# Scores of two heads in three passes of 64 rows on two row groups, instead of two passes of 128 rows per head

## The chip, the core and the metric

The kernel is one program on one NeuronCore of a Trainium2 chip. The metric is the device time of one execution in microseconds (us), median of several runs. The engines are TensorE (PE, with its weight loads shown apart as PEld), VectorE (DVE), ScalarE (ACT), GpSimd (POOL) and SyncE (SP, which issues DMAs). Each runs its own instruction list in order, and they meet through semaphores. PSUM has eight banks of 128 partitions x 512 fp32 words; TensorE writes there, and DVE and ACT read from there.

## The reference, cut to what matters

One transformer layer on x of shape (16, 512, 128): attention with 16 query heads and 4 key/value heads of width 64, then a mixture of experts. Each of the two is preceded by a layer norm and its result is normalised and added to x. The part that the change touches is the scores:

```python
q = _lora_proj(x, Wq, qA, qB).reshape(b, s, NQ, HD).transpose(0, 2, 1, 3)    # NQ = 16, HD = 64
k = _lora_proj(x, Wk, kA, kB).reshape(b, s, NKV, HD).transpose(0, 2, 1, 3)   # NKV = 4
q = _rope(q, cos_h, sin_h)
k = _rope(k, cos_h, sin_h)
k = jnp.repeat(k, rep, axis=1)                                               # 4 query heads share a key head
attn = jax.nn.softmax(jnp.einsum('bhqd,bhkd->bhqk', q, k) * ATTN_SCALE, axis=-1)
out = jnp.einsum('bhqk,bhkd->bhqd', attn, v)
```

All is fp32. The kernel gets near fp32 accuracy on TensorE by splitting an operand into a high part (rounded to fp32r) and a low part (the rest), and multiplying the parts in fast fp32r passes.

## The kernel before, in words

**Attention** runs over 16 batches of 64 units. A unit is one head and one tile of 128 queries against all 512 keys. Units u and u+1 with u even are the two heads of a pair at the same query tile (`unit`, L311). A unit goes through:

- `scores` (PE, L1150): two fp32r matmuls, moving 512 keys, into one PSUM bank (L1164, L1165). The stationary operand is `q_stack`: high part of q on partitions 0 to 63, low part on 64 to 127. `k_stack` holds the high part of k on both halves (first matmul), and the low part on both halves (second). So all four products of the parts are summed.
- `maxima` (DVE, L840): the negated row maximum.
- `exp` (ACT, L612): the exponential with the row sum.
- `turn_probs` (PE, L1172): four 128x128 transposes into one of two banks `ps_turned`.
- `copy_turned` (ACT, L622): copies them to SBUF.
- `attend` (PE, L1183): probabilities by v. At odd slots four fp32 matmuls of one group of four units, as eight instructions of 64 columns, the two heads on the two column halves of the array.

**The order** is written out by hand. Slot u of PE holds `turn_probs(u)`, `scores(u+3)`, then at odd u the attends of the group before, then whatever else belongs there. Slot u of DVE begins with `maxima(u+3)`; slot u of ACT is `exp(u+2)`, `copy_turned(u)`, then the rest. The scores go to three banks `ps_scores` in turn (`bank_of`), the last unit of a batch to `ps_prep`.

**Beside the units**, the slots of a batch carry the preparation of the next batch and the finish of the one before:

- From slot 10 on, every even slot has one job (`do_job`): 12 projections of q, k, v (`proj`: PE L1141 to L1143, DVE `rope_products` L804 to L809, POOL `rotate` L514) and 12 `turn`s: PE transposes to `ps_prep` (L1147), ACT copies the high part (`stack_hi`, L600 for q, L604 for k), DVE makes the low part (`stack_lo`, L822 for q, L827 for k). `proj(n+1)` stands one job ahead of `turn(n)`, so past the first they alternate: turn(n) is at slot 14 + 4n. n = 0, 3, 6, 9 (slots 14, 26, 38, 50) are k, the others are q; turn(11), a q, is at slot 58. All jobs use the one bank `ps_prep`, so each job of PE waits until the job before has been read: a projection waits for `stacked`, which `stack_lo` of the turn before it raises (`wait_prep_free`, L1120).
- Slots 1 to 7: layer norm of the next batch's x, its transpose by PE at slot 6 (L1117), `x_hi` on ACT (L589) and `x_lo` on DVE (L794) at slot 7.
- Finish of the batch before: `inverse_rows` on PE at slot 1 (L1194), `inverse_hi` on ACT (L633) and `inverse_lo` on DVE (L850) at slot 2; at slots 3 to 10 one `spread_inverse` on PE (L1204, a matmul over 48 rows) and one `scale_out` on DVE (L855), each waiting for the other; at slots 9 to 16 `out_hi` on DVE (L861) and `out_low` on POOL (L521); at slots 11 to 18 one `project` on PE (L1210 to L1212).
- The scores of unit 63 go to `ps_prep` and so wait, at slot 60, until all 12 turns of the next batch are stacked.

**Experts** follow for the last 700 us and are not touched.

Of the kernel before, what the change touches and what calls it, by code (L numbers as in the profile page):

```python
# [33 lines left out]
P = 128  # L34
# [32 lines left out]
def layer_program(nc, ctx, args, x1_dram, out):  # L67
# [18 lines left out]
    def sb(name, shape, dt=F32):  # L86
        return ctx.enter_context(nc.sbuf_tensor(name, shape, dt))
# [11 lines left out]

    q_stack, k_stack, at_stack = [], [], []  # L100
    for i in range(2):
        at_stack.append(next_tensor())
        q_stack.append(sb(f"q_stack{i}", [P, NQ, S], F32R))
        k_stack.append(sb(f"k_stack{i}", [P, NKV, 2, S], F32R))
# [206 lines left out]
    def unit(u):  # L311
        g = u // 4
        pair, half = g // 2, g % 2
        qt = 2 * half + u % 4 // 2
        return pair * 2 + u % 2, qt
# [8 lines left out]
    def before_in_bank(u):  # L324

        return u - 4 if u < 3 else u - 3
# [259 lines left out]
    def _(act):  # L586
# [4 lines left out]
        def stack_hi(c, j, n):  # L591
            tt, col = tile_and_columns(n)
            cols = slice(tt * P, tt * P + P)
            act.wait_ge(prep_pe, c.nth(PREP_PE, 1 + j + 1))
            bank = prep_bank(c, ("turn", n))
            for s in range(2):
                rows = slice(s * HD, s * HD + HD)
                if col < 2:
                    src = bank[rows, :].rearrange("p (h t) -> p h t", h=4)
                    last = nc.scalar.activation(q_stack[c.parity][0:HD, 8 * col + s:8 * col + 8:2, cols], src, ACT.Copy)  # L600
                else:
                    src = bank[rows, 0:2 * P].rearrange("p (h t) -> p h t", h=2)
                    for d in range(2):
                        last = nc.scalar.activation(k_stack[c.parity][d * HD:d * HD + HD, s:NKV:2, 0, cols], src, ACT.Copy)  # L604
                last.then_inc(stacked_hi, 1)

# [160 lines left out]
    def _(dve):  # L767
# [44 lines left out]
        def stack_lo(c, n):  # L812
            tt, col = tile_and_columns(n)
            cols = slice(tt * P, tt * P + P)
            bank = prep_bank(c, ("turn", n))
            for s in range(2):
                dve.wait_ge(stacked_hi, c.nth(2 * PROJ, 2 * n + s + 1))
                rows = slice(s * HD, s * HD + HD)
                if col < 2:
                    heads = q_stack[c.parity][:, 8 * col + s:8 * col + 8:2, cols]  # L820
                    src = bank[rows, :].rearrange("p (h t) -> p h t", h=4)
                    last = nc.vector.tensor_tensor(heads[HD:2 * HD], src, heads[0:HD].bitcast(F32), ALU.subtract)  # L822
                else:
                    src = bank[rows, 0:2 * P].rearrange("p (h t) -> p h t", h=2)
                    for d in range(2):
                        heads = k_stack[c.parity][d * HD:d * HD + HD, s:NKV:2, :, cols]
                        last = nc.vector.tensor_tensor(heads[:, :, 1, :], src, heads[:, :, 0, :].bitcast(F32), ALU.subtract)  # L827
            last.then_inc(stacked, 1)
# [184 lines left out]
        def slot(b, left=0, first=False):  # L1013
            for u in range(UNITS):
                if u + 3 < UNITS:
                    maxima(b, u + 3)
                elif left:
                    maxima(b.plus(1), u + 3 - UNITS)
                if left and u == PREP_STATS:
# [55 lines left out]
        for n in range(PROJ + 2):  # L1075
            if n < PROJ:
                rope_products(c, job_of["proj", n], n)
            if n >= 2:
# [5 lines left out]
                                wo_hi[:].rearrange("p (a c) d -> p a (c d)", a=2).bitcast(F32), ALU.subtract).then_inc(set_dve, 1)  # L1084
        for u in range(3):
            maxima(c, u)
# [20 lines left out]
    def _(pe):  # L1107
# [42 lines left out]
        def scores(b, u, left=1):  # L1150
            head, qt = unit(u)
            if u == 0:
                pe.wait_ge(stacked, b.nth(PROJ, PROJ))
            before = before_in_bank(u) + 1
            if u == UNITS - 1:
                if left:
                    pe.wait_ge(stacked, b.nth(PROJ, 2 * PROJ))
                else:
                    pe.wait_ge(route_dve, ROUTE)
            elif b.has(UNITS, before):  # L1160
                pe.wait_ge(exped, b.nth(UNITS, before))
            out = bank_of(u)
            q = q_stack[b.parity][:, head, qt * P:(qt + 1) * P]
            mm(out[:], q, k_stack[b.parity][:, head // 4, 0, :], start=True, stop=False)  # L1164
            mm(out[:], q, k_stack[b.parity][:, head // 4, 1, :], start=False, stop=True).then_inc(scored, 1)  # L1165

# [111 lines left out]
        def slot(b, left=0, first=False):  # L1278
            for u in range(UNITS):
                turn_probs(b, u)  # L1280
                if u + 3 < UNITS:
                    scores(b, u + 3, left)
                elif left:
                    scores(b.plus(1), u + 3 - UNITS)
                if u >= 4 or not first:
# [60 lines left out]
        for j, job in enumerate(jobs):  # L1346
# [7 lines left out]
            do_job(c, j, job)  # L1354
        for u in range(3):
            scores(c, u)
        pe.wait_ge(set_dve, 9)
# [62 lines left out]
```

## Time and profile before

| | us |
|---|---|
| three runs | 2671.06, 2676.8, 2679.74; median 2676.8 |
| profiled execution, first to last instruction (its own time is known by this span alone) | 2685.1 |
| PE busy | 2538.3 (95%) |
| ACT busy | 2069.4 (77%) |
| DVE busy | 1961.7 (73%) |
| POOL busy | 911.2 (34%) |
| scores, L1164 and L1165: busy PE | 480.8 and 398.3, 1008 matmuls each beside the 16 in `ps_prep` |
| transposes of probabilities, L1172 | 644.0 |
| attends, L1183 | 556.3 |

How to read it: busy time is the union of an engine's instructions, and a matmul counts from its issue to the end of its pipeline, so the next has begun long before. What a matmul really occupies is the step from it to the next one in the chain of waits. A line of that chain is: start, us, engine, what is written, line of the kernel, count.

### The profile page before, as it was taken

How to read it: one execution, taken by the hardware profiler on the slowest of the kernel's cores; microseconds unless marked ns; L12 is line 12 of the kernel's file. 1: busy time of each engine (PE TensorE's matmuls, PEld its weight loads, DVE VectorE, ACT ScalarE, POOL GpSimd, SP SyncE). 2: the span in 40 equal slices, each digit the busy share in tenths (PEclk: the TensorE clock that was granted, in tenths of full speed). 3: DMA queues.
4: the chain of work that ended last, by engine and by line, in shares of the span. 5: the costliest groups of instructions: out<-in, count | busy, mean ns of one | idle time of the engine just before them, and what ended most of it. 6: DMA issues, size and time to landing. Idle time of an engine off the chain costs nothing.

```text
span 2685.1 us, 50444 instructions
## 1 busy us (share of the span) xinstructions
PE 2538.3 (95%) x14782; PEld 1774.5 (66%) x14782; DVE 1961.7 (73%) x3810; ACT 2069.4 (77%) x4491; POOL 911.2 (34%) x969
## 2 busy tenths in 40 slices
PE   7899999999999999999999999999998888888887
PEld 5666666666666666666666666666656667666666
DVE  4778777777878777777878777777766667676765
ACT  2797888979788887979788887979756666666666
POOL 1113132221313122121313222131236666666666
PEclk9899999999999999999999999999989999999999
DMA  1000000000000000000000000001000000000000
GB/s 37 5 1 13 9 5 9 5 10 5 9 10 9 9 5 10 5 9 6 13 9 5 10 5 9 9 1 44 17 9 13 17 19 23 12 23 16 20 20 20
DMA packets 58841, 32.81 MB, mean 12 GB/s; under 512 B 3830, under 2 KB 57892, under 8 KB 58588
## 3 DMA queue, kind: packets, MB, share of 16 engines
q1 hardware_dynamic: 56796, 28.38, 3.8%
q8 instruction: 122, 2.00, 0.3%
q10 hardware_dynamic: 1792, 1.36, 0.2%
q14 instruction: 131, 1.07, 0.1%
HBM read 21.34 MB, written 8.39 MB: 11 GB/s over the span
## 4 chain that ended last, share of the span: by engine, by line
PE 71%; issue 11%; DVE 7%; ACT 5%; POOL 3%; DVEq 2%; POOLq 0%; ACTq 0%; DMA 0%; SPq 0%
PE ps_turned L1172 17%; PE ps_out L1183 16%; PE ps_scores L1165 7%; PE ps_scores L1164 7%; POOL gated_lo L528 2%; DVE neg_max L840 2%; PE ps_prep L1147 2%; PE ps_post L1204 2%; PE ps_post L1210 2%; ACT probs L612 2%; PE ps_prep L1142 1%; PE ps_prep L1141 1%; PE ps_prep L1143 1%; PE ps_post L1211 1%; PE ps_post L1212 1%
## 5 line engine op out<-in xcount | busy, mean ns | idle before, releaser
L840 DVE TENSOR_REDUCE neg_max<-ps_scores 128x1 f32<-128x512 f32 x1008 | 689.2, 688 | 319.4 <-PE ps_scores L1165 309.1
L612 ACT ACTIVATE probs<-ps_scores,neg_max 128x512 f32<-128x512 f32 x1008 | 696.3, 691 | 183.6 <-DVE neg_max L840 161.6
L622 ACT ACTIVATE probs_t<-ps_turned 128x512 f32<-128x512 f32 x1024 | 611.7, 597 | 66.2 <-PE ps_turned L1172 64.5
L1172 PE MATMUL ps_turned<-ident,probs 128*128 128x128 f32 x4096 | 644.0, 280 | 11.8 <-issue 6.4
L1172 PEld LDWEIGHTS ps_turned<-ident,probs 128*128 128x128 f32 x4096 | 464.8, 141 | 237.8 <-issue 149.3
L1183 PE MATMUL ps_out<-probs_t,v_sb 128*64 128x256 f32 x4096 | 556.3, 392 | 0.2
L528 POOL TENSOR_TENSOR gated_lo<-gated,gated_hi 128x512 fp32r<-128x512 f32 x320 | 419.5, 1321 | 216.9 <-ACT gated_hi L663 200.9
L1164 PE MATMUL ps_scores<-k_stack,q_stack 128*128 128x512 f32 x1008 | 480.8, 477 | 2.1 <-DVE q_stack L822 2.1
L1183 PEld LDWEIGHTS ps_out<-probs_t,v_sb 128*64 128x64 f32 x4096 | 249.0, 136 | 259.8 <-issue 157.9
L514 POOL TENSOR_TENSOR rope_c<-rope_c,rope_s 128x256 f32<-128x256 f32 (+1 forms) x192 | 127.7, 665 | 828.0 <-DVE rope_s L809 828.0
L1165 PE MATMUL ps_scores<-k_stack,q_stack 128*128 128x512 f32 x1008 | 398.3, 395 | 0.0
L521 POOL TENSOR_TENSOR o_lo<-o_t,o_hi 128x512 fp32r<-128x512 f32 x128 | 164.2, 1283 | 333.1 <-DVE o_hi L861 320.5
L654 ACT ACTIVATE hidden<-ps_scores,bias_cols 128x512 f32<-128x512 f32 x256 | 176.0, 688 | 109.8 <-PE ps_scores L1255 102.7
L663 ACT ACTIVATE gated_hi<-gated 128x512 fp32r<-128x512 f32 x320 | 199.5, 624 | 36.5 <-DVE gated L960 35.0
L822 DVE TENSOR_TENSOR q_stack<-ps_prep,q_stack 64x512 fp32r<-64x512 f32 x240 | 165.5, 689 | 55.5 <-ACT q_stack L600 53.8
L612 ACT ACTIVATION_READ_ACCUMULATOR probs<-ps_scores,neg_max 128x1 f32 x1008 | 202.5, 201 | 0.0
L1165 PEld LDWEIGHTS ps_scores<-k_stack,q_stack 128*128 128x128 f32 x1008 | 194.4, 193 | 0.2
L1164 PEld LDWEIGHTS ps_scores<-k_stack,q_stack 128*128 128x128 f32 x1008 | 192.3, 191 | 2.7 <-DVE q_stack L822 2.5
L960 DVE TENSOR_TENSOR gated<-hidden,ps_scores 128x512 f32<-128x512 f32 x96 | 65.7, 684 | 145.5 <-ACT hidden L654 145.5
L600 ACT ACTIVATE q_stack<-ps_prep 64x512 fp32r<-64x512 f32 x240 | 141.9, 591 | 20.9 <-PE ps_prep L1147 17.8
L505 POOL TENSOR_TENSOR rstd<-mean_var,eps 128x4 f32<-128x4 f32 x64 | 12.8, 201 | 363.8 <-DVE mean_var L773 363.8
L960 DVE TENSOR_TENSOR gated<-hidden,ps_turned 128x512 f32<-128x512 f32 x160 | 107.9, 675 | 31.2 <-ACT hidden L654 30.1
(185 smaller groups left out, 3989.5 us busy)
## 6 DMA issues: line engine op xcount, KB each, us to landing
x_in<-in_L_attn_x_dram SPq DMA_DIRECT2D x16, 256.0 KB, 3.1
x_again<-in_L_attn_x_dram SPq DMA_DIRECT2D x16, 256.0 KB, 3.2
x_after_attention<-x SPq DMA_DIRECT2D x16, 256.0 KB, 2.3
x_in<-x_after_attention SPq DMA_DIRECT2D x16, 256.0 KB, 2.9
xe_again<-x_after_attention SPq DMA_DIRECT2D x16, 256.0 KB, 3.1
out_dram<-out_sb SPq DMA_DIRECT2D x16, 256.0 KB, 2.3
probs_t<-in_L_attn_Wq_dram ACTq DMA_DIRECT2D x1, 512.0 KB
probs_t<-in_L_attn_Wo_dram ACTq DMA_DIRECT2D x1, 512.0 KB, 8.0
```

Source lines behind the costliest of these rows:

```text
L528: nc.gpsimd.tensor_tensor(gated_lo[:, c % RING, :], gated[:, c % RING, :], gated_hi[:, c % RING, :].bitcast(F32), ALU.subtract).then_inc(g ...
L612: nc.scalar.activation(probs[:, u % 4, :], bank_of(u)[:], ACT.Exp, bias=neg_max[:, u % 4:u % 4 + 1], accum_out=sums[b.parity][:, qt, head: ...
L622: nc.scalar.activation(probs_t[g % 2][:, u % 2, :, qo:qo + P], ps_turned[u % 2][:].rearrange("p (k q) -> p k q", k=4), ACT.Copy).then_inc( ...
L654: nc.scalar.activation(dst[:, c % RING, :], ps_hidden[c % 2][:], ACT.Silu, bias=bias_cols[:, c:c + 1]).then_inc(activated, 1)
L663: nc.scalar.activation(gated_hi[:, c % RING, :], gated[:, c % RING, :], ACT.Copy).then_inc(gated_hi_done, 1)
L822: last = nc.vector.tensor_tensor(heads[HD:2 * HD], src, heads[0:HD].bitcast(F32), ALU.subtract)
L840: nc.vector.reduce_max(neg_max[:, u % 4:u % 4 + 1], bank_of(u)[:], AX_X, negate=True).then_inc(maxed, 1)
L960: nc.vector.tensor_tensor(gated[:, c % RING, :], hidden[:, c % RING, :], ps_weight[c % 3][:], ALU.mult).then_inc(weighted, 1)
L1164: mm(out[:], q, k_stack[b.parity][:, head // 4, 0, :], start=True, stop=False)
L1165: mm(out[:], q, k_stack[b.parity][:, head // 4, 1, :], start=False, stop=True).then_inc(scored, 1)
L1172: last = turn(ps_turned[u % 2][:, k * P:(k + 1) * P], probs[:, u % 4, k * P:(k + 1) * P], ident[:])
L1183: last = mm(ps_out[HD * j:HD * j + HD, half * 256:half * 256 + 256], v_sb[b.parity][:, k, kv * HD:(kv + 1) * HD], probs_t[g % 2][:, j, k, ...
```

## The change

The scores of a pair of units are issued together, as three terms of two matmuls each: q high by k high, q low by k high, q high by k low. The product of the two low parts is no longer computed. Each matmul has 64 rows: the even head's operands lie on partitions 0 to 63, the odd head's on 64 to 127, and the two write to different banks. `q_stack` becomes `q_pair`, which holds the even heads on the lower and the odd heads on the upper half, high and low parts in different columns. So the high part of q is made from a transposed bank by one ACT copy and the low part by one DVE subtraction of 128 partitions, where there were two of 64 each; for k the four copies and four subtractions stay, but DVE waits once, for all four copies, where it waited for the first two and then for the other two.

The order changes too: at even u PE issues the scores of u+2 and u+3 ahead of `turn_probs(u)`, and DVE takes the maxima of both; at odd u there are no scores. Both units' scores wait until the bank of the second is free, that is for `exp(u)`. Ahead of the first slot there are two units of scores where there were three.

```diff
--- before.py
+++ after.py
@@ -97,10 +97,10 @@
 
         return (nc.sbuf_base + 31) // 32 * 32
 
-    q_stack, k_stack, at_stack = [], [], []
+    q_pair, k_stack, at_stack = [], [], []
     for i in range(2):
         at_stack.append(next_tensor())
-        q_stack.append(sb(f"q_stack{i}", [P, NQ, S], F32R))
+        q_pair.append(sb(f"q_pair{i}", [P, 2, PAIRS, S], F32R))
         k_stack.append(sb(f"k_stack{i}", [P, NKV, 2, S], F32R))
     at_wqkv = next_tensor()
     wqkv_hi = sb("wqkv_hi", [P, QKV], F32R)
@@ -593,16 +593,15 @@
             cols = slice(tt * P, tt * P + P)
             act.wait_ge(prep_pe, c.nth(PREP_PE, 1 + j + 1))
             bank = prep_bank(c, ("turn", n))
-            for s in range(2):
-                rows = slice(s * HD, s * HD + HD)
-                if col < 2:
-                    src = bank[rows, :].rearrange("p (h t) -> p h t", h=4)
-                    last = nc.scalar.activation(q_stack[c.parity][0:HD, 8 * col + s:8 * col + 8:2, cols], src, ACT.Copy)
-                else:
-                    src = bank[rows, 0:2 * P].rearrange("p (h t) -> p h t", h=2)
+            if col < 2:
+                last = nc.scalar.activation(q_pair[c.parity][:, 0, 4 * col:4 * col + 4, cols],
+                                            bank[:].rearrange("p (h t) -> p h t", h=4), ACT.Copy)
+            else:
+                for s in range(2):
+                    src = bank[s * HD:s * HD + HD, 0:2 * P].rearrange("p (h t) -> p h t", h=2)
                     for d in range(2):
                         last = nc.scalar.activation(k_stack[c.parity][d * HD:d * HD + HD, s:NKV:2, 0, cols], src, ACT.Copy)
-                last.then_inc(stacked_hi, 1)
+            last.then_inc(stacked_hi, 1)
 
         def exp(b, u):
             head, qt = unit(u)
@@ -813,15 +812,14 @@
             tt, col = tile_and_columns(n)
             cols = slice(tt * P, tt * P + P)
             bank = prep_bank(c, ("turn", n))
-            for s in range(2):
-                dve.wait_ge(stacked_hi, c.nth(2 * PROJ, 2 * n + s + 1))
-                rows = slice(s * HD, s * HD + HD)
-                if col < 2:
-                    heads = q_stack[c.parity][:, 8 * col + s:8 * col + 8:2, cols]
-                    src = bank[rows, :].rearrange("p (h t) -> p h t", h=4)
-                    last = nc.vector.tensor_tensor(heads[HD:2 * HD], src, heads[0:HD].bitcast(F32), ALU.subtract)
-                else:
-                    src = bank[rows, 0:2 * P].rearrange("p (h t) -> p h t", h=2)
+            dve.wait_ge(stacked_hi, c.nth(PROJ, n + 1))
+            if col < 2:
+                pairs = slice(4 * col, 4 * col + 4)
+                last = nc.vector.tensor_tensor(q_pair[c.parity][:, 1, pairs, cols], bank[:].rearrange("p (h t) -> p h t", h=4),
+                                               q_pair[c.parity][:, 0, pairs, cols].bitcast(F32), ALU.subtract)
+            else:
+                for s in range(2):
+                    src = bank[s * HD:s * HD + HD, 0:2 * P].rearrange("p (h t) -> p h t", h=2)
                     for d in range(2):
                         heads = k_stack[c.parity][d * HD:d * HD + HD, s:NKV:2, :, cols]
                         last = nc.vector.tensor_tensor(heads[:, :, 1, :], src, heads[:, :, 0, :].bitcast(F32), ALU.subtract)
@@ -1012,10 +1010,12 @@
 
         def slot(b, left=0, first=False):
             for u in range(UNITS):
-                if u + 3 < UNITS:
-                    maxima(b, u + 3)
-                elif left:
-                    maxima(b.plus(1), u + 3 - UNITS)
+                if u % 2 == 0:
+                    for v in (u + 2, u + 3):
+                        if v < UNITS:
+                            maxima(b, v)
+                        elif left:
+                            maxima(b.plus(1), v - UNITS)
                 if left and u == PREP_STATS:
                     norm_x(b.plus(1))
                 if left and u == PREP_NORM:
@@ -1082,7 +1082,7 @@
         dve.wait_ge(set_dve, 8)
         nc.vector.tensor_tensor(wo_lo[:].rearrange("p (a c) d -> p a (c d)", a=2), wo_fold,
                                 wo_hi[:].rearrange("p (a c) d -> p a (c d)", a=2).bitcast(F32), ALU.subtract).then_inc(set_dve, 1)
-        for u in range(3):
+        for u in range(2):
             maxima(c, u)
         slots(dve, slot)
         a = Batch(NB - 1)
@@ -1148,21 +1148,26 @@
                 last.then_inc(prep_pe, 1)
 
         def scores(b, u, left=1):
-            head, qt = unit(u)
+
+            pair, qt = unit(u)[0] // 2, unit(u)[1]
             if u == 0:
                 pe.wait_ge(stacked, b.nth(PROJ, PROJ))
-            before = before_in_bank(u) + 1
-            if u == UNITS - 1:
+            if u == UNITS - 2:
                 if left:
                     pe.wait_ge(stacked, b.nth(PROJ, 2 * PROJ))
                 else:
                     pe.wait_ge(route_dve, ROUTE)
-            elif b.has(UNITS, before):
-                pe.wait_ge(exped, b.nth(UNITS, before))
-            out = bank_of(u)
-            q = q_stack[b.parity][:, head, qt * P:(qt + 1) * P]
-            mm(out[:], q, k_stack[b.parity][:, head // 4, 0, :], start=True, stop=False)
-            mm(out[:], q, k_stack[b.parity][:, head // 4, 1, :], start=False, stop=True).then_inc(scored, 1)
+                pe.wait_ge(exped, b.nth(UNITS, before_in_bank(u) + 1))
+            elif b.has(UNITS, before_in_bank(u + 1) + 1):
+                pe.wait_ge(exped, b.nth(UNITS, before_in_bank(u + 1) + 1))
+            q, k = q_pair[b.parity], k_stack[b.parity]
+            for term, (of_q, of_k) in enumerate(((0, 0), (1, 0), (0, 1))):
+                for odd in range(2):
+                    rows = slice(odd * HD, odd * HD + HD)
+                    last = mm(bank_of(u + odd)[:], q[rows, of_q, pair, qt * P:(qt + 1) * P], k[rows, pair // 2, of_k, :],
+                              start=(term == 0), stop=(term == 2))
+                    if term == 2:
+                        last.then_inc(scored, 1)
 
         def turn_probs(b, u):
             pe.wait_ge(exped, b.nth(UNITS, u + 1))
@@ -1277,11 +1282,12 @@
 
         def slot(b, left=0, first=False):
             for u in range(UNITS):
+                if u % 2 == 0:
+                    if u + 2 < UNITS:
+                        scores(b, u + 2, left)
+                    elif left:
+                        scores(b.plus(1), 0)
                 turn_probs(b, u)
-                if u + 3 < UNITS:
-                    scores(b, u + 3, left)
-                elif left:
-                    scores(b.plus(1), u + 3 - UNITS)
                 if u >= 4 or not first:
                     for k in ATTEND_AT.get(u % 4, ()):
                         attend(b if u >= 4 else b.plus(-1), (u // 4 - 1) % GROUPS, k)
@@ -1352,8 +1358,7 @@
                     last = mm(out, oa_raw[:, o * P:(o + 1) * P], lora_b[:, OCH, :], start=False, stop=True)
                 last.then_inc(set_pe, 1)
             do_job(c, j, job)
-        for u in range(3):
-            scores(c, u)
+        scores(c, 0)
         pe.wait_ge(set_dve, 9)
         slots(pe, slot)
         a = Batch(NB - 1)
```

## Rows read from the trace of the kernel before

**Rows 1.** Busy time by stretch, one whole batch (start:end, length, busy us)
```profile
551.90:671.20 119.30, 119.06 (x761) 80.25 (x762) 91.76 (x168) 100.61 (x235) 28.31 (x36) 1.00 0.03 8
```
**Rows 2.** The page's chain that ended last, by engine
```profile
PE 71%; issue 11%; DVE 7%; ACT 5%; POOL 3%; DVEq 2%; POOLq 0%; ACTq 0%; DMA 0%; SPq 0%
```
**Rows 3.** Chain in order of time, slots 26 and 27 (a k turn at 26)
```profile
606.30 0.59 PE ps_turned L1172 x4
606.89 0.23 PE ps_scores L1164
607.12 0.24 PE ps_scores L1165
607.36 0.22 PE ps_prep L1147 x2
607.57 0.44 PE ps_turned L1172 x4
...
608.48 1.01 PE ps_out L1183 x8
```
**Rows 4.** The same chain where `spread_inverse` and `project` stand
```profile
683.41 0.42 PE ps_post L1204
683.83 0.59 PE ps_turned L1172 x4
...
685.90 0.43 PE ps_post L1204
...
694.52 0.43 PE ps_post L1210
```
**Rows 5.** Timeline of the attends of slot 27, first two and first four instructions
```profile
608.41 0.44 PE L1183 MATMUL ps_out<-probs_t,v_sb 128*64 128x256 f32 x2
608.41 0.65 PE L1183 MATMUL ps_out<-probs_t,v_sb 128*64 128x256 f32 x4
```
**Rows 6.** Timeline around the k turn of slot 26
```profile
606.23 0.66 PE L1172 MATMUL ps_turned<-ident,probs 128*128 128x128 f32 x4
606.34 0.69 ACT L612 ACTIVATE probs<-ps_scores,neg_max 128x512 f32<-128x512 f32 x1 [0.39 <-DVE neg_max L840]
607.02 0.59 ACT L622 ACTIVATE probs_t<-ps_turned 128x512 f32<-128x512 f32 x1
607.61 1.56 ACT L604 ACTIVATE k_stack<-ps_prep 64x256 fp32r<-64x256 f32 x4
608.41 1.73 DVE L827 TENSOR_TENSOR k_stack<-ps_prep,k_stack 64x256 fp32r<-64x256 f32 x4 [0.32 <-ACT k_stack L604]
610.38 0.40 PE L1141 MATMUL ps_prep<-wqkv_hi,xt_hi 128*128 128x512 f32 x1
```
**Rows 7.** Groups by line and form (busy us, mean ns of one)
```profile
L1183 PE MATMUL ps_out<-probs_t,v_sb 128*64 128x256 f32 x4096 | 556.3, 392 | 0.2
L1165 PE MATMUL ps_scores<-k_stack,q_stack 128*128 128x512 f32 x1008 | 398.3, 395 | 0.0
L840 DVE TENSOR_REDUCE neg_max<-ps_scores 128x1 f32<-128x512 f32 x1008 | 689.2, 688 | 319.4 <-PE ps_scores L1165 309.1 <-ACT probs L612 3.0
L822 DVE TENSOR_TENSOR q_stack<-ps_prep,q_stack 64x512 fp32r<-64x512 f32 x240 | 165.5, 689 | 55.5 <-ACT q_stack L600 53.8
L600 ACT ACTIVATE q_stack<-ps_prep 64x512 fp32r<-64x512 f32 x240 | 141.9, 591 | 20.9 <-PE ps_prep L1147 17.8
L521 POOL TENSOR_TENSOR o_lo<-o_t,o_hi 128x512 fp32r<-128x512 f32 x128 | 164.2, 1283 | 333.1 <-DVE o_hi L861 320.5 <-issue 6.6 <-PE ps_post L1212 5.9
L861 DVE CAST o_hi<-o_t 128x512 fp32r<-128x512 f32 x128 | 85.0, 664 | 0.7
L633 ACT ACTIVATE inv_split<-ps_post 16x512 fp32r<-16x512 f32 x16 | 9.1, 571 | 1.0 <-PE ps_post L1194 1.0
L850 DVE TENSOR_TENSOR inv_split<-ps_post,inv_split 16x512 fp32r<-16x512 f32 x16 | 10.9, 680 | 3.3 <-ACT inv_split L633 2.9
```
**Rows 8.** Busy time by stretch, 30 us ahead of the first batch
```profile
50.00:80.00 30.00, 18.39 (x64) 11.70 (x62) 28.82 (x55) 14.99 (x31) 12.43 (x20) 0.70 0.00 1
```

## The prediction, made before the changed kernel had run

> **What bounds the kernel now.** I read the windows of one whole batch first, then the chain, then the timeline. In a batch of 119.3 us PE is busy 119.06, ACT 100.6 and DVE 91.8 [rows 1]. Over the whole span the chain is PE for 71% [rows 2]. Busy PE overstates, since a matmul counts until its pipeline ends, so the chain in order of time is what to trust: in slots 26 and 27 each PE instruction follows the one before with no piece of another engine between [rows 3]. So attention is bound by TensorE's issue, and a change has to be priced in steps of that chain. The other engines have some 15% to 25% of slack in sum. Whether they also have it in latency is the second question.
>
> The steps: a pass of 512 columns 0.23 us; four transposes 0.44; four after the attends 0.59; the attends 1.01 [rows 3]. For one pair of units with no job that is T 0.59 + S 0.46 + T 0.44 + S 0.46 + A 1.01 = 2.96 us. (T transposes, S scores, A attends.)
>
> **The passes.** Before, a pair has four full passes: 0.92 us. After, it has six passes of 64 rows on two row groups. If the two groups run side by side this is three steps, 0.69 us; if one after the other, six, 1.38 us. No row here shows two row groups at once. The nearest are the attends, which stand on two column groups: the first two instructions take 0.44 us together, four take 0.65, so each further two cost 0.21 [rows 5]. One of them lasts 0.39 on average [rows 7], nearly as long as the first two together, so the two halves run at the same time. I take the side-by-side case for rows too and keep 1.38 as the other end.
>
> The Trainium skill says the same of row groups ("TensorE: Matmul & The Clock Gate", Packing small matmuls: four row tiles of 512 columns measured 3.07 times as fast). No run here shows it yet.
>
> **What changing the shape costs.** The saving of 0.23 us per pair has a price that the trace does show. `spread_inverse` (L1204) has 48 rows, so it is a matmul on part of the rows, between full ones. It takes 0.42 us after transposes and 0.43 after attends, where a full pass takes 0.23, and the transposes behind it take 0.59 where others take 0.44 [rows 3, 4]. So entering costs 0.20 and leaving 0.15. The same is seen at the attends: T behind them 0.59, and a full fp32r pass behind them 0.43 [rows 4]. After the change the array goes per pair: attends, scores on half the rows, full transposes, attends. That is one more shape than before. The pair becomes S 0.43 + 2 x 0.23 = 0.89, T 0.59, T 0.44, A 1.01 = 2.93 us. Instead of 0.23 the change saves 0.03 per pair, 1.0 us per batch of 32 pairs.
>
> The Trainium skill has the rule behind this ("TensorEngine Tiling (Array Packing)", Key Properties: changing the tiling mode drains the engine, changing only the tile doesn't). The rows agree: 0.42 against 0.23. Without the rule's drain at the scores, a pair would be 2.73 us (below, third rival).
>
> Neighbours in a batch: at slots 3, 5, 7 and 9 `spread_inverse` stands just before the scores; it has then paid for the entry, 4 x 0.20 = 0.8 saved. At slots 1, 11, 13, 15 and 17 full-width work (L1194, `project`) stands between attends and scores, had paid for the way out of the attends, and now the scores pay an entry and T behind them is 0.59: 5 x 0.15 = 0.75 lost. They cancel. Pure TensorE work: 16 batches x -1.0 = **-16 us**.
>
> **Ahead of the first batch** DVE is busy 28.8 of 30 us [rows 8], so there it is the bound. It loses 8 of 16 q subtractions of 0.69 [rows 7], 5.5 us; each k now waits for four copies instead of two. I take **-4 us** (between -5.5 and 0). The same saving in the batches, 8 x 0.69 on DVE and 8 x 0.59 on ACT [rows 7], is off the path: PE is the bound there.
>
> **What the new order does to the waits.** Before, the scores of u+3 stood behind T(u), so at T(u) the scores of u+2 had long been there: `exp(u+2)` began 0.11 us after T(u), `copy_turned(u)` 0.79 and the k copies 1.38 us after it [rows 6]. After, the scores of u+2 end just as T(u) begins. Call that moment 0. The last pass ends 0.16 later (it lasts 0.395, and the next may start after 0.23 [rows 3, 7]), the maximum takes 0.69 [rows 7], each hand-over some 0.04 (estimate from 606.34 + 0.68 against 607.02 and the like): `exp(u+2)` starts at 0.93, the copy 0.68 later at 1.61, what stands behind it 0.59 later, at **2.20**, where it was 1.38 [rows 6]. Everything that ACT does last in an even slot is late by 0.8 us. PE meanwhile comes sooner to what waits for it, since no scores stand in the odd slot. Five places pay:
>
> - *k turns, slots 26, 38, 50.* k copies 2.20 to 3.76 (1.56 [rows 6]). DVE before began with half of them done, 0.80 after their start; now after all four. 3.80 + 1.73 = 5.53. The next projection needs this bank. PE gets there after T 0.59, the turn 0.22, T 0.44, A 1.01, S 0.89, T 0.59 = 3.74. Stall 1.8 us. Check on before: the subtractions end at 610.14 and the projection starts at 610.38 [rows 6], so there was 0.24 of slack and it is gone: 0.8 later ACT, 0.8 later DVE, 0.4 earlier PE. 3 x 1.8 = 5.4 us per batch.
> - *k turn, slot 14.* PE has two `project` more on the way (0.69 and 0.89), which cover the projection: 5.32 against 5.53. But `out_hi` stands behind the k subtractions on DVE (0.66), then `out_low` on POOL (1.28) [rows 7]: ready at 7.5, wanted by the `project` of slot 16 at 6.0. 1.5 us.
> - *Slot 60.* The scores of 62 and 63 are now one, at the head of slot 60, and 63 needs all turns stacked. The turn of slot 58 is a q: copy 2.20 to 2.79, subtraction to 3.52. PE comes at T 0.59, turn 0.44, T 0.44, A 1.01 = 2.48. 1.05 us.
> - *`inverse`, slot 2.* ACT copy 0.57 to 2.77, DVE 0.68 to 3.49 [rows 7]; the first `spread_inverse` is wanted at 0.59 + 0.44 + 1.01 = 2.04. 1.45 us.
> - *`x_lo`, slot 7.* ACT comes to `x_hi` at 3.5 (one more exp and copy), done 4.06; `x_lo` (sized like the q subtraction, 0.69) to 4.8, then `scale_out`, of like size, to 5.5. The `spread_inverse` of slot 8 is wanted at 4.76. 0.75 us.
>
> A q turn elsewhere has its low part at 3.52 and is wanted at about 3.96: no stall. Queued behind a stalled projection are T(u+3) and the attends, and nothing catches up, since PE is the bound. Sum per batch 5.4 + 1.5 + 1.05 + 1.45 + 0.75 = 10.15 us, for the 15 batches that prepare another one or finish one: **+152 us**.
>
> Sum: 2685.1 - 16 - 4 + 152 = 2817 for the profiled execution. That one is 8.3 us over the median of the runs, so on the median: 2676.8 + 132 = **2809 us**, 4.9% slower.
>
> **Rivals.**
> 1. *The cover holds* (faster). The engines' sums leave 19 us of ACT and 27 of DVE per batch [rows 1]. If the k subtractions are done 3.74 us after T(u), and the others by their marks, the stalls are nothing and 2676.8 - 16 - 4 = 2657 remains. For it: before, no such place stalls. Against: the slack at the k turn was 0.24 and I count 2.0 against it. Decided at that mark; if half of every stall is hidden it is about 2733, still slower.
> 2. *Row groups one after the other.* 0.69 more per pair, 512 pairs: +353. The k turns and slot 14 stall 0.69 less each, `x_lo` hardly: 6.65 us per batch, 100. 2676.8 + 353 + 100 - 20 = 3110. For it: six passes in both groups write the same PSUM partitions, which the attends' two halves don't. Against: different banks, and the column groups of rows 5.
> 3. *No drain at the scores.* Pair 2.73 instead of 2.96: -118. Stalls grow, since PE arrives sooner by 0.35 at the k turns and 0.15 elsewhere: 12 per batch, 178. 2733. Against it are rows 4.
> 4. *The loop of a pair.* From scores to the exp that frees the next bank: 0.89 + 0.16 + 0.69 + 0.08 + 0.69 + 0.1 = 2.6 of 2.93. If ACT's copies of outputs or hand-overs eat the 0.3 and 0.2 more in each pair, +102: 2911.
>
> **How the numbers follow.** Forecast 0.52 (own range 2740 to 2860: half of the stalls hidden, or a third more). Rival 1 0.18, rival 2 0.10, rival 3 0.08, rival 4 0.12. The range 2650 to 2920 leaves out rival 2 and tails. A measurement of this kernel tells 0.3%, 8 us, from no change. Faster 0.18 (rival 1), same 0.04 (between rival 1 and the forecast), slower 0.78.
>
> **What would show it.** In the chain of after: scores of a pair as about 0.43, 0.23, 0.23, and T 0.59 behind them. If the drain is not there, 0.23 and 0.44 (rival 3); if the groups are serial, six steps of 0.23 (rival 2). PE waiting for DVE L827's line at the projections of slots 16, 28, 40, 52, 1.8 us each; for `inverse_lo` 1.45; at slot 60 for a q subtraction 1.05. Batches of about 128 us where that of rows 1 has 119.3. PE's busy share down from 99% in a batch. Batches of 119 us would make the prediction wrong.

## The result and the profile after

The changed kernel takes 2812.9 us, median of four runs (2807.68 to 2814.67), against 2678.3 us for the kernel before (four runs). The ratio is 1.0497, 95% interval 1.0473 to 1.0521: slower by 5%. Beside the later experiments the kernel before took 2684.3, 2682.8 and 2684.1 us. So a difference in us between kernels of different sessions may be off by some 6 us; each ratio is taken against the kernel before in its own session. The profiled execution has a span of 2805.9 us, against 2685.1 before, so there the difference is 121 us where the medians show 135.

Busy time of one batch inside the loop, as [rows 1] has it for before (start:end, length, then PE, PEld, DVE, ACT, POOL):

```profile
704.20:834.10 129.90, 119.04 (x826) 75.70 (x824) 82.26 (x160) 93.25 (x228) 27.99 (x36) 1.00 0.03 8
```

The batch is 10.6 us longer than that of [rows 1] at the same busy time of PE. 3.7 us of that are an idle time of PE at the edge of the loop, which this stretch holds and that of [rows 1] doesn't (below). DVE and ACT do 9.5 and 7.4 us less. The work saved on them bought nothing: the batch has grown by idle time of PE.

The chain in order of time, from the projection of slot 32 to the transposes of slot 35, which have jobs and no stall (start, us, instruction):

```profile
647.46 0.23 PE ps_prep L1141
647.69 0.23 PE ps_prep L1142
647.92 0.23 PE ps_prep L1143
648.15 0.44 PE ps_turned L1177 x4
648.59 1.01 PE ps_out L1188 x8
649.61 0.89 PE ps_scores L1167 x6
650.50 0.59 PE ps_turned L1177 x4
651.08 0.44 PE ps_prep L1147 x4
651.52 0.44 PE ps_turned L1177 x4
```

Six score passes take 0.89 us, the transposes behind them 0.59, the next 0.44, the attends 1.01. That is 2.93 us per pair of units, against 2.96 in [rows 3]. Each part has the length that the prediction worked out from the rows of before.

The timeline of the six scores of slot 38, from its first instruction to the second, fourth and sixth:

```profile
656.52 0.50 PE L1167 MATMUL ps_scores<-k_stack,q_pair 64*128 64x512 f32 x2
656.52 0.73 PE L1167 MATMUL ps_scores<-k_stack,q_pair 64*128 64x512 f32 x4
656.52 0.96 PE L1167 MATMUL ps_scores<-k_stack,q_pair 64*128 64x512 f32 x6
```

Each further two passes add 0.23 us, as one full pass did. The two row groups do run side by side.

Now the k turn of slot 38, timeline, to be read beside [rows 6]:

```profile
657.41 0.66 PE L1177 MATMUL ps_turned<-ident,probs 128*128 128x128 f32 x4
657.52 1.29 DVE L838 TENSOR_REDUCE neg_max<-ps_scores 128x1 f32<-128x512 f32 x2 [1.05 <-PE ps_scores L1167]
658.24 0.69 ACT L611 ACTIVATE probs<-ps_scores,neg_max 128x512 f32<-128x512 f32 x1 [1.20 <-DVE neg_max L838]
658.92 0.59 ACT L621 ACTIVATE probs_t<-ps_turned 128x512 f32<-128x512 f32 x1
659.40 1.54 ACT L603 ACTIVATE k_stack<-ps_prep 64x256 fp32r<-64x256 f32 x4
660.57 0.65 PE L1177 MATMUL ps_turned<-ident,probs 128*128 128x128 f32 x4
660.97 1.73 DVE L825 TENSOR_TENSOR k_stack<-ps_prep,k_stack 64x256 fp32r<-64x256 f32 x4 [2.17 <-ACT k_stack L603]
662.76 0.50 PE L1141 MATMUL ps_prep<-wqkv_hi,xt_hi 128*128 128x512 f32 x1 [1.54 <-DVE k_stack L825]
663.56 0.60 PE L1177 MATMUL ps_turned<-ident,probs 128*128 128x128 f32 x4
```

The exp starts 0.83 us after the transposes (0.11 in [rows 6]), because it had to wait for the maximum of scores that had only just been made. The k copies start 1.99 after them (1.38), and DVE waits 2.17 us for all four. The projection waits 1.54 us for DVE with PE idle.

What PE itself waited for in 14 batches (engine, line, waited for: us in total, times, longest):

```profile
PE ps_prep L1141 <- DVE k_stack L825: 64.4, 42, 1.5
PE ps_scores L1167 <- issue: 18.5, 5, 3.9
PE ps_post L1209 <- DVE inv_split L848: 17.5, 14, 1.3
PE ps_post L1215 <- POOL o_lo L521: 14.6, 14, 1.0
PE ps_post L1209 <- DVE o_t L853: 4.1, 14, 0.3
```

(a sixth line has 0.2 us in all). The same view of the kernel before, all that it has:

```profile
PE ps_turned L1172 <- issue: 6.4, 5, 1.5
PE ps_turned L1172 <- ACT probs_t L622: 3.5, 15, 0.2
```

Four of the five lines are named in the prediction: the k turns (three per batch), the inverse, `out_low` behind the k turn of slot 14, and `scale_out` behind `x_lo`. These idle times begin only when the last matmul's pipeline has ended, so a stall in steps of the chain is some 0.1 to 0.5 us longer. The second line is not in the prediction: five waits of 3.7 us at the edges of the loop over batches.

### The profile page after: what moved, and what is told of

It is laid out like the page before. It is cut to its first block, busy times and chain, and to the rows that moved or that the text cites. A ratio compares the mean times of both kernels' runs of the same rounds, so it can differ in the third digit from the quotient of the medians.

```text
span 2805.9 us, 52108 instructions
## 1 busy us (share of the span) xinstructions
PE 2541.8 (91%) x15806; PEld 1701.8 (61%) x15806; DVE 1812.2 (65%) x3682; ACT 1946.3 (69%) x4363; POOL 909.5 (32%) x969
## 4 chain that ended last, share of the span: by engine, by line
PE 63%; issue 15%; DVE 9%; ACT 6%; POOL 4%; DVEq 2%; ACTq 0%; POOLq 0%; DMA 0%; SPq 0%
PE ps_out L1188 15%; PE ps_turned L1177 14%; PE ps_scores L1167 13%; DVE neg_max L838 2%; POOL gated_lo L528 2%; PE ps_prep L1147 2%; ACT probs_t L621 2%; PE ps_prep L1141 2%; ACT k_stack L603 2%; DVE k_stack L825 2%; PE ps_post L1209 1%; POOL o_lo L521 1%; PE ps_prep L1143 1%; PE ps_post L1215 1%; PE ps_prep L1142 1%
## 5 line engine op out<-in xcount | busy, mean ns | idle before, releaser
L838 DVE TENSOR_REDUCE neg_max<-ps_scores 128x1 f32<-128x512 f32 x1008 | 649.5, 686 | 363.5 <-PE ps_scores L1167 334.9
L1177 PEld LDWEIGHTS ps_turned<-ident,probs 128*128 128x128 f32 x4096 | 456.2, 141 | 231.4 <-issue 136.6
L1188 PE MATMUL ps_out<-probs_t,v_sb 128*64 128x256 f32 x4096 | 564.2, 397 | 0.4 <-issue 0.2
L1167 PE MATMUL ps_scores<-k_stack,q_pair 64*128 64x512 f32 x3024 | 509.6, 426 | 22.6 <-issue 18.5
L1167 PEld LDWEIGHTS ps_scores<-k_stack,q_pair 64*128 64x128 f32 x3024 | 261.9, 186 | 217.4 <-issue 173.9
L825 DVE TENSOR_TENSOR k_stack<-ps_prep,k_stack 64x256 fp32r<-64x256 f32 x240 | 101.2, 422 | 132.5 <-ACT k_stack L603 130.1
L818 DVE TENSOR_TENSOR q_pair<-ps_prep,q_pair 128x512 fp32r<-128x512 f32 x120 | 83.0, 692 | 146.8 <-ACT q_pair L597 146.8
L1141 PE MATMUL ps_prep<-wqkv_hi,xt_hi 128*128 128x512 f32 x180 | 86.7, 482 | 70.5 <-DVE k_stack L825 70.5
L1259 PE MATMUL ps_scores<-xe_lo,w_hi 128*128 128x512 f32 x320 | 128.5, 402 | 0.0
L1258 PE MATMUL ps_scores<-xe_hi,w_hi 128*128 128x512 f32 x320 | 127.6, 399 | 0.0
```

The costliest lines, as they stand in the source:

```text
L838: nc.vector.reduce_max(neg_max[:, u % 4:u % 4 + 1], bank_of(u)[:], AX_X, negate=True).then_inc(maxed, 1)
L1167: last = mm(bank_of(u + odd)[:], q[rows, of_q, pair, qt * P:(qt + 1) * P], k[rows, pair // 2, of_k, :], start=(term == 0), stop=(term == 2))
L1177: last = turn(ps_turned[u % 2][:, k * P:(k + 1) * P], probs[:, u % 4, k * P:(k + 1) * P], ident[:])
L1188: last = mm(ps_out[HD * j:HD * j + HD, half * 256:half * 256 + 256], v_sb[b.parity][:, k, kv * HD:(kv + 1) * HD], probs_t[g % 2][:, j, k, ...
```

## The experiments

The theory at this point: the passes give back nearly all that they save in changes of the array's shape; the loss is the lead that the scores had, which shows as stalls at a few places; and about 30 us come from the loop's edges.

**The wait for k in halves.**

```diff
                         last = nc.scalar.activation(k_stack[...][d * HD:d * HD + HD, s:NKV:2, 0, cols], src, ACT.Copy)
+                    if s == 0:
+                        last.then_inc(stacked_hi, 1)
             last.then_inc(stacked_hi, 1)
...
                 for s in range(2):
+                    if s == 1:
+                        dve.wait_ge(stacked_hi, c.nth(PROJ + TT, n + (n + 2) // 3 + 2))
                     src = bank[s * HD:s * HD + HD, 0:2 * P].rearrange("p (h t) -> p h t", h=2)
```

> The changed kernel, but DVE waits for the k copies in two halves again, as before the change. Theory (the stalls behind a k turn are the path): DVE starts 0.8 us sooner, so the projections of slots 28, 40, 52 stall 1.0 instead of 1.8 us, and slot 16 0.8 less: 3.2 us in each of 15 batches, 48 us, 2765 us (1.032 of before). Rival (the loss is in shape changes and at the loop's edge, and the k stalls only hide other waits that then show): 2805 or more.

Measured: 2762.3 us, ratio 1.0288 (1.0264 to 1.0311). The predicted 48 us are 50 between the medians. In the traces a batch away from the loop's edges takes 123.1 us instead of 126.2: 3.1 less, where 3.2 were expected. The same 42 waits of PE are half as long:

```profile
PE ps_prep L1145 <- DVE k_stack L829: 31.5, 42, 0.8
```

So the k turns are on the path with all that they lose, and the one wait for four copies alone was 2% of the kernel.

**Both heads on one row group.**

```diff
-                    rows = slice(odd * HD, odd * HD + HD)
+                    rows = slice(0, HD)
```

> The changed kernel, with the odd head's matmuls on rows 0 to 63 as well (it computes the even head's scores twice). Same instructions, shape and order, but one row group. Theory (two row groups run side by side, three steps for six passes): three more steps of 0.23 per pair, 512 x 0.69 = +353, less 0.69 at four stalls in 15 batches, -41: 3125 us. Rival (the groups already ran one after the other): 2813.

Measured: 3119.4 us, ratio 1.1625 (1.1568 to 1.1681). The chain has the six passes at 1.58 us, 0.69 more than in the changed kernel:

```profile
702.40 1.58 PE ps_scores L1167 x6
703.98 0.58 PE ps_turned L1177 x4
```

The six steps are there, so in the changed kernel the two row groups do run side by side. It is worth 307 us here. That this is so near to the sum (3119 against 3125) is in part luck. A batch with no edge and no fall of the clock takes 143.8 us against 126.2, 17.6 more, where 22.1 - 2.8 = 19.3 were expected. And in this trace the granted clock was low for long stretches, which the sum didn't have:

```profile
1110.00:1112.00 2.00, 2.00 (x8) 1.21 (x9) 1.66 (x5) 1.96 (x6) 0.00 (x0) 0.50 0.00 0
1126.00:1128.00 2.00, 2.00 (x7) 1.23 (x8) 1.01 (x3) 1.72 (x4) 0.00 (x0) 0.50 0.00 0
```

The Trainium skill says that row groups run concurrently ("TensorE: Matmul & The Clock Gate", Packing small matmuls). These two runs agree, for fp32r and two groups of 64.

**The order alone.** The kernel before with scores of two units together and the maxima likewise, and its own full passes and stacks:

```diff
-                turn_probs(b, u)
-                if u + 3 < UNITS:
-                    scores(b, u + 3, left)
+                if u % 2 == 0:
+                    if u + 2 < UNITS:
+                        scores(b, u + 2, left)       # two passes for u + 2, then two for u + 3
+                ...
+                turn_probs(b, u)
```

> The kernel before with the new order alone: scores of two units together at even slots, ahead of the transposes, two full 128-row passes per head, q and k stacked as before. Theory (the order loses the lead and so makes the stalls): a pair takes 3.01 us (0.43 + 3 x 0.23, 0.44, 0.44, 1.01), +0.05 or 26 us in all; stalls of about 1.1 at k turns, 0.2 at q turns, 1.6 at the inverse, 0.4 at slot 8, with slot 16 some 7 us per batch, 105; the loop's edge +27: about 2835 us. Rival (the order is free and the half-row shape costs): 2700.

Measured: 2771.4 us, ratio 1.0323 (1.0297 to 1.0348). The sign and the cause hold: with the old passes, the new order alone costs 87 us. The size doesn't: 2835 is 158 above the kernel before. The pair is as expected (chain, slots without a stall):

```profile
619.10 0.43 PE ps_scores L1167
619.52 0.23 PE ps_scores L1168
619.75 0.24 PE ps_scores L1167
619.99 0.23 PE ps_scores L1168
620.22 0.44 PE ps_turned L1175 x4
```

The stalls are smaller: the projection's slot behind a k turn is 0.64 us longer, from transposes to transposes, than behind a q turn (1.77 against 1.13), where I had said 1.1, and at q turns and at slot 8 there is none. What I had left out: here the first head's two passes come first, so its maximum can start before the block ends. In the changed kernel the terms alternate between the heads and both end together. In the traces the exp starts 0.47 us after the transposes here (657.13 against 656.66) and 0.83 in the changed kernel. By steps I count 0.46 for this lead, and 1.1 - 0.46 would be the 0.64 seen, 0.2 - 0.46 no stall; that this lead alone explains the smaller stalls was not tested. So the order that lets the row groups run side by side also delays the first exp, by 0.36 us in these traces. That second cost of the passes was in my sum for the changed kernel only as part of the 0.93, not under its name. In all, a batch away from the loop's edges is 124.3 us against 119.05 in the kernel before, 5.2 more where 8 to 9 were expected, and the five edges together cost 7 us more than before, where 27 were expected.

**The loop over batches written out**, in the changed kernel:

```diff
-        if NB > 4:
-            with eng.Fori(0, NB // 2 - 2) as i:
-                slot(Batch(2, i), left=2)
-                slot(Batch(3, i), left=2)
+        for n in range(2, NB - 2):
+            slot(Batch(n), left=NB - 1 - n)
```

> The changed kernel with the loop over batches written out. Theory: at five edges PE is idle 3.7 us during its branch and then runs some 3 us longer in the next batch at the lower of its two clock levels; without them each pair of batches takes 252.4 instead of 259.3 us: 5 x 6.9 = 34 us less, 2779. Rival (code loading costs as much when written out, or the clock falls at the stalls anyway): 2813.

Measured: 2769.8 us, ratio 1.0325 (1.0303 to 1.0347): 43 us less, where 34 were expected. One batch of it (start:end, length, busy, and the granted clock as the third number from the end):

```profile
444.75:570.95 126.20, 119.03 (x827) 75.61 (x825) 82.38 (x160) 92.96 (x228) 28.05 (x36) 1.00 0.03 7
```

126.2 against the 129.9 above. This is the batch that my stalls should be compared with; in the kernel before a batch away from the edges takes 119.05. Of the 43 us, 31 lie in the attention (from the first `inverse_rows` to the last one: 1879.7 us instead of 1910.4), and 12 behind it (see the next experiment).

What happens at an edge shows in the timeline of the changed kernel, with the attends behind it:

```profile
1092.85 0.96 PE L1167 MATMUL ps_scores<-k_stack,q_pair 64*128 64x512 f32 x6 [3.64 <-issue]
1095.33 1.98 PE L1188 MATMUL ps_out<-probs_t,v_sb 128*64 128x256 f32 x8
```

and of the kernel before:

```profile
1031.58 0.65 PE L1172 MATMUL ps_turned<-ident,probs 128*128 128x128 f32 x4 [1.18 <-issue]
```

PE is idle 3.64 us against 1.18. And the granted clock behind the edge, in the changed kernel (start:end, length, busy times, clock, DMA):

```profile
1092.80:1098.00 5.20, 5.15 (x28) 2.93 (x29) 2.85 (x11) 2.42 (x6) 0.99 (x2) 0.67 0.02 5
1103.00:1107.00 4.00, 4.00 (x21) 2.09 (x17) 3.35 (x8) 2.49 (x7) 0.00 (x0) 0.67 0.01 2
```

and in the kernel before:

```profile
1031.50:1036.70 5.20, 5.12 (x35) 3.83 (x36) 3.17 (x12) 4.16 (x10) 0.80 (x2) 1.00 0.03 8
```

A mean of 0.67 means that for part of the stretch the clock was at 1.2 instead of 2.4 GHz. After an idle time of 3.64 us it fell; after one of 1.18 it did not. It fell a second time in the same batch, behind the wait of 1.30 us for the inverse. This is so at all five edges of the changed kernel (idle 3.61 to 3.86), and at none of the kernel before (1.18 to 1.45). In steps of the chain the edge is 2.4 us longer than before, and two later slots are some 1.5 us longer each. The eight attends behind this edge take 1.98 us where others take 1.08.

The rival had a small part: without any edge the clock still fell three times in this trace, each time behind one of the 42 waits of 1.54 us for `k_stack`:

```profile
885.57 0.67 PE L1139 MATMUL ps_prep<-wqkv_hi,xt_hi 128*128 128x512 f32 x1 [1.54 <-DVE k_stack L823]
886.00:888.00 2.00, 2.00 (x9) 1.32 (x9) 2.00 (x4) 1.41 (x4) 0.00 (x0) 0.50 0.00 0
```

Each of these three batches takes 127.8 us instead of 126.2. So the five edges cost more than the 31 us between the traces: a pair of batches in the loop of the changed kernel takes 259.4 us where two at 126.2 take 252.4, 35 us in all five.

**The same in the kernel before.**

> The kernel before with the loop over batches written out. In the trace of before the five edges cost some 1.3 us each, and a little of the next batch: theory 8 us less, 0.997 of before. Rival (the edge costs as much as in the changed kernel, which lost 43 us of 2813 by it): 0.985.

Measured: 2661.0 us, ratio 0.9908 (0.9891 to 0.9925), 22 us less. That is more than the 8 expected and less than the rival's 40. In the trace the batches give only 8 us of it (last batch starts at 1860.8 instead of 1868.6). The span of the profiled execution is 24 us shorter; the other 16 lie behind the attention, where the same helper writes out the loop of the experts as well. I had forgotten that. So the edges of the attention cost 8 us in the kernel before and 35 in the changed one, and 27 us of the difference between the kernels are theirs.

**ACT serves the waiting first.** With k in halves, and:

```diff
-                copy_turned(b, u)
                 if not first and u == POST_INV:
                     inverse_hi(b.plus(-1))
...
                         stack_hi(b.plus(1), j, job[1])
+                copy_turned(b, u)
```

> k copies in two halves, and ACT does the copies that others wait for (high parts of q and k, of x and of the inverse) before the slot's copy of the turned probabilities, not behind it. Theory (ACT's place behind one exp and one copy is what makes the stalls): each is 0.6 us earlier, so slots 28, 40, 52 stall 0.4 instead of 1.0, slot 16 0.5 less, slot 3 0.5 less, slot 8 not at all: 3.2 us in each of 15 batches, 48 us under the kernel with the halves alone, 2714 us, 1.012 of before. Rival (the transposes of the next slot now wait for the later copy of the turned probabilities): no gain, 1.029.

Measured: 2722.4 us, ratio 1.0133 (1.0116 to 1.0150): 40 us less than with the halves alone, 48 expected. PE's own waits in 14 batches:

```profile
PE ps_turned L1181 <- ACT probs_t L623: 25.3, 42, 0.6
PE ps_scores L1171 <- issue: 19.1, 5, 4.0
PE ps_post L1213 <- DVE inv_split L852: 10.9, 14, 0.8
```

The 42 waits for `k_stack` are gone, and in their place stand 42 of 0.6 us for `probs_t`: the rival's wait, at the k turns alone, since only there do four copies stand ahead of the copy that the next transposes need. So both theories had a part: the place behind exp and copy makes the stalls, and moving it pays until the copy itself is late.

**Both repairs and no loop.**

> The same with the loop written out. Theory: the two repairs add, 2714 - 43 = 2671 us, 0.996 of before. What is left of the change is then the 16 us less of TensorE work, the smaller start and some 1.7 us of stalls per batch. Rival (the edges hide behind the repaired waits): 2700.

Measured: 2682.9 us, median of ten runs, ratio 1.0005 (0.9988 to 1.0022), 12 us over the expectation. Its batch is 120.73 us long, the written-out kernel before has 119.07:

```profile
670.02:790.75 120.73, 118.16 (x826) 75.32 (x824) 82.63 (x160) 92.72 (x228) 28.09 (x36) 1.00 0.03 8
```

```profile
670.10:789.17 119.07, 118.84 (x763) 80.06 (x761) 92.02 (x168) 100.77 (x236) 27.79 (x36) 1.00 0.03 8
```

With most stalls and all edges repaired, the change still has no gain: PE is busy 0.7 us less and the batch is 1.7 longer, by the stalls still left. Against the written-out kernel before it loses 22 us. The written-out kernel before, at 2661.0 us, is faster than both kernels of this study.

**Full passes, three instead of six.**

```diff
-            for term, (of_q, of_k) in enumerate(((0, 0), (1, 0), (0, 1))):
-                for odd in range(2):
-                    rows = slice(odd * HD, odd * HD + HD)
+            for odd, term, (of_q, of_k) in ((0, 0, (0, 0)), (0, 1, (1, 0)), (1, 0, (0, 1))):
+                last = mm(bank_of(u + odd)[:], q[:, of_q, pair, ...], k[:, pair // 2, of_k, :], ...)
```

> The changed kernel with three full passes of 128 rows per pair of units instead of six of 64: the same three steps, in the same order, without the half-row shape. The scores it computes are not the reference's (each sums over both heads' rows, two products in one bank and one in the other). Theory (after the attends a full pass costs its entry of 0.20 as well, but leaving the half rows costs 0.15 before the transposes): a pair takes 0.43 + 2 x 0.23 + 0.44 + 0.44 + 1.01 = 2.78 instead of 2.93, 512 x 0.15 = 77 us less; the transposes come sooner and the k stalls grow by 0.15, 8 us: 2744 us. Rival (the shape costs nothing on the way out and T 0.59 behind the scores has another cause): 2813. Rival (the shape costs both ways against full passes, 0.35): 2645.

Measured: 2733.4 us, ratio 1.0200 (1.0164 to 1.0237), 79 us less than the changed kernel, where 77 less 8 were expected. The chain, first behind `project`, then behind the attends:

```profile
603.53 0.69 PE ps_scores L1165 x3
604.22 0.44 PE ps_turned L1175 x4
611.16 0.89 PE ps_scores L1165 x3
612.05 0.44 PE ps_turned L1175 x4
```

Three steps again, and the transposes behind them take 0.44: the 0.59 is the way out of the half-row shape. Behind the attends three full passes take the same 0.89 as six half passes do, so the 0.20 of entry is paid there with either shape. Behind full-width `project` they pay no way in (0.69). In the trace a batch away from the edges takes 121.7 us instead of 126.2, 4.5 less where 4.8 - 0.5 were expected. That is 63 us of the 79 in the 14 whole batches. The edges make most of the rest: PE idles 2.2 to 2.4 us at them instead of 3.6 to 3.9, and the clock fell at one of the five where it fell at all five. The k turns stall more, as they should when PE arrives sooner. The rule of the Trainium skill that a change of the tiling mode drains the engine ("TensorEngine Tiling (Array Packing)", Key Properties) agrees with this run and with the 0.42 of [rows 4].

## Why the prediction was right

It gave 2809 us; the median is 2812.9. The mechanism is the one that the runs show, but that the sum is right to 4 us is luck: it had 28 us too many in the batches and left out the 27 of the loop's edges. By the spans of the two profiled executions it is further off, 121 us against 132 predicted; 7 of these 11 lie behind the attention, which takes 708.3 us from the last `inverse_rows` to the end in the trace of before and 701.2 in that of after.

- **What bounds**: right. PE stays the bound, and every part of a pair has the length that the steps of the chain gave.
- **The passes side by side**: right, 0.23 per two. Shown by the run with one row group.
- **The price of the shape**: right. Entry and exit are seen in the chain of after. The run with full passes shows that the exit belongs to the half rows alone, and the entry to any pass behind the attends. The pair is 2.93.
- **The start**: -4 predicted. The first transposes of the first batch come at 77.0 instead of 84.3, so -7. The term was mis-sized: I had taken a part of the 5.5 us off for the longer k wait. Where the rest came from was not tried.
- **k turns, slots 28, 40, 52**: predicted 1.8 each. The step from one slot's transposes to the next is 2.99 us there (660.57 to 663.56 above) and 1.18 in slot 32, which has a projection and no k turn before it (646.81 to 647.99): 1.81. The hit hides two misses: DVE was done at 5.2 after the start of the transposes, not 5.5, but the first projection pass behind the wait takes 0.50 of the chain where I had put 0.23 (662.76 above). Shown as cause by the run with halves.
- **Slot 14's k turn**: predicted 1.5 at the `project` of slot 16 by way of `out_hi` and `out_low`. The wait is for `o_lo`, and the step between the transposes is 3.36 (739.22 to 742.58) against 1.87 in slot 12 (729.24 to 731.11): 1.49.
- **The inverse**: predicted 1.45. 1.3 in steps (idle 1.3 at most in the waits).
- **x_lo**: predicted 0.75, measured 0.36. This term was mis-sized: I let each ACT instruction behind the copy begin 0.59 after it, but after the copy of turned probabilities the next starts 0.48 later (658.92 to 659.40 above). Over the two copies on that way it makes 0.2 of the 0.4; the rest I can't place.
- **Slot 60**: predicted 1.05. There is none. The step that failed is the reading of the job list: turn(11) is not at slot 58, as the prediction and the description of the kernel ahead of it have it, but at slot 56. Behind the last projection two turns follow each other, so turn(10) is at 54 and turn(11) at 56. The q turn is stacked a whole pair of slots earlier than I counted. 1.05 x 15 = 16 us too many.
- **Loop edges**: not in the prediction. I read slots inside a batch and never the step from one batch to the next. They make 27 us of the difference between the kernels (35 against 8).

Per batch outside the loop's edges 10.15 - 1.0 = 9.15 was predicted; 126.2 - 119.05 = 7.15 was found. Over the 14 whole batches that is 28 us too many, 15 of it slot 60, 5 `x_lo`, 2 the inverse. Stalls in steps are 3 x 1.81 + 1.49 + 1.3 + 0.36 = 8.6; with the -1.0 of TensorE work that gives 7.6, so 0.45 stays unexplained, 6 us in 14 batches.

The rivals: the cover did not hold (rival 1), though with two repairs and no edges it is nearly reached. Serial groups (rival 2) is refuted: with one row group the six passes take 1.58 us, and 0.89 in the changed kernel. No drain (rival 3) is refuted by the 0.59 and 0.89 in the chain. The loop of a pair (rival 4) was not seen: clean slots are at 2.93 with no wait.

Where the 5% comes from, three kernels show that change one thing after the other. The order alone, with old passes, is 1.0323 of before. The packed passes with the wait for k still in halves are 1.0288. The one wait for all k copies brings 1.0497. In batches away from the edges these are 119.05, 124.3, 123.1 and 126.2 us: the order costs 5.2, the packed passes with their stacks of q gain 1.2, the one wait costs 3.1. The whole times of the second and third kernel are not clearly apart (1.0297 to 1.0348 against 1.0264 to 1.0311), so the gain rests on the batches of the traces. The dearer edges are inside the ratios (7 us of them come with the order, most of the 27 with the packed passes). So most of the loss is not the packing's own: it is the lead of the scores, one semaphore wait that was changed along with it, and the edges.

## What to carry to other kernels

Price a packing of the array in steps of the chain, with the way in and the way out of the shape: here 0.20 in and 0.15 out, less the 0.15 that the way out of the attends had cost anyway, against 0.23 saved. Ask next how far ahead the moved work stood. An engine with a quarter of its time free still became the wait, since what it does last in a slot moved 0.6 us and its consumer came 0.4 us sooner. And read the seams too: the slot where a list of jobs ends, and the step from one turn of a loop to the next.

## What the runs showed of the hardware that I had not expected

- The idle time of PE at a loop edge is not fixed: 1.18 to 1.45 us in the kernel before and 3.61 to 3.86 in the changed one, at the same loop. With the order alone it was 1.70 to 2.16, with three full passes in the new order 2.17 to 2.39, and with the six half passes on one row group, the same list of instructions as in the changed kernel, 1.61 to 2.55:

```profile
1322.22 0.49 PE L1167 MATMUL ps_scores<-k_stack,q_stack 128*128 128x512 f32 x1 [2.01 <-issue]
1301.80 0.95 PE L1165 MATMUL ps_scores<-k_stack,q_pair 128*128 128x512 f32 x3 [2.31 <-issue]
1543.43 1.65 PE L1167 MATMUL ps_scores<-k_stack,q_pair 64*128 64x512 f32 x6 [1.61 <-issue]
```

So the new order makes a part of the longer edge, and neither the order nor the number of instructions makes all of it. Why two row groups idle longest was not tried and stays open.
- The granted clock fell at all five edges with an idle time of 3.61 to 3.86 us and at none with 1.18 to 1.45. Between them it was mixed: three of five with 1.70 to 2.16 (the order alone), one of five with 2.17 to 2.39 (full passes), and behind 3 of 42 waits of 1.54 in the changed kernel without the loop. A fall there cost 1.6 us (127.8 against 126.2). So a long idle time is paid a second time, and a run of short ones sometimes.
- Two row groups of fp32r passes cost the step of one full pass (0.23 us for two), though both write the same PSUM partitions in two banks.
